# A decoder layer on one core: bias table read backwards by TensorE, first scores in four banks, loads moved, orders laid out anew

## The chip, the cores and the metric

The kernel runs on one core of a Trainium2 chip. The core has TensorE (matrix products into PSUM), VectorE, ScalarE and GpSimd, and SyncE, which here only issues DMAs. The metric is the device time of one execution in microseconds, taken as the median of several runs. Lower is better.

## The reference

The input x has 16 batches of 256 rows of 256 values; a context of the same shape comes with it. One layer is computed with three parts, each added to its own input:

```
x = x + attention(layernorm(x))          # 16 heads of 16; softmax(q k^T / 16) + bias table; then a layer norm with gamma, beta
x = x + mlstm(layernorm(x), ctx, ctx)    # 4 heads of 64; gates, running max, decay matrix; head norm
x = x + ffn(layernorm(x))                # 256 -> 1024 -> 256, silu(gate) * up, activations rounded to 8 bits, weights to -1, 0, 1
```

In the attention, `rel_bias_table[i - j + const]` is added to the probability of row i and column j **after** the softmax, so that its product with the values is separate from that of the probabilities: `out = softmax @ v + bias @ v`. The bias depends on i - j and the head alone (a Toeplitz matrix per head).

## The kernel before

**Stages.** The batches go in eight pairs. Each batch passes these steps: `p_*` (layer norm, turning x, projections of queries, keys and values), `s_*` (a first pass over the scores for each row's maximum), `a_*` (scores again, exponentials, products with the values, the bias product, norm), `m_*` (the mLSTM), `q_*` (norm and rounding of the FFN's input) and `f_*` (the FFN). The pipeline overlaps steps of neighbouring pairs: while one pair is in `m_*`, the next is in `p_*` and `s_*`. The FFNs of all batches run at the end.

**Orders.** No engine decides at run time. For each engine a table of slots (PE_SLOTS, ACT_SLOTS, DVE_SLOTS, POOL_SLOTS, SP_SLOTS) gives steps a key within a pair, PAIR_AT and FFN_AT give each pair and each FFN batch an offset, and `run` (L149) sorts steps by their sum. Each engine issues its steps in that order, and each step begins with the semaphore waits that it needs. A step that waits holds everything behind it on its engine. The unit of the keys means nothing to the chip; only the order does. The dictionary WEIGHTS (L53) hangs the work on the FFN weights (sum of magnitudes, mean, scaling, rounding) ahead of certain steps.

**Queries and keys.** A projection leaves TensorE in float32 in the bank `pbank`. ScalarE writes its bfloat16 part (L705), VectorE the remainder (L844), ScalarE the middle part (L708), GpSimd the low part (L617). Query and key parts (384 KB each) are saved to HBM in two DMAs (`p_save`, L510), and come back laid out by head as two stacks a batch: six DMAs of 192, 128 and 64 KB for heads 0 to 7 (`p_stack` k = 0, the low stack) and six for heads 8 to 15 (k = 1, the high stack). SP issues all of these.

**Scores.** `s_pair` makes four products, two heads with 256 rows, in the two banks `ps`; VectorE reduces them to maxima (L847). The next `s_pair` waits for that reduction (`s_max`). `a_pair` makes the scores again, in the two banks `pt`, and ScalarE takes their exponential (L721).

**The bias table.** `toep[p, h, c]` must hold the table of head h from an offset that falls with c and grows with p. The DMA (L482, 3072 KB in runs of 1536 bytes) brings it with an offset that grows with both, into the place of `x2` of later batches; ScalarE copies it with a step of -1 into `toep` (L701), as a part of the step `p_turn` of batch 0. After it the weights of the FFN (three of 1024 KB, L515) may be loaded to the same place, in SP's step `p_save` of batch 1. The bias product `a_bias` (L1069) streams `toep` as the moving operand, 32 instructions a step, four column tiles side by side.

**The start.** SP loads x of batches 0 and 1, the three attention weights, the gate weights, the bias table, then small vectors. TensorE waits for all three attention weights before its first instruction (L985). GpSimd sets rows 96 to 98 of both key stacks to 1.0 (`key_ones`, L574) in batch 0's `p_ln`, and waits for all small loads in batch 1's `p_ln`.

Of the kernel before, what the change touches and what calls it, by code (L numbers as in the profile page):

```python
# [7 lines left out]
F32 = mybir.dt.float32  # L8
# [6 lines left out]
P = 128  # L15
# [14 lines left out]
EARLY = 4  # L30
PAIRS = B // 2
# [21 lines left out]
WEIGHTS = {  # L53
    ("p_hat", 2, 0): ("sum", 0), ("p_turn", 2, 0): ("sum", 1), ("p_qk", 2, 0): ("sum", 2), ("p_qk", 2, 1): ("mean", 0),
    ("p_turn", 3, 0): ("scale", 0), ("p_qk", 3, 0): ("scale", 1), ("p_qk", 3, 1): ("scale", 2),
    ("p_ln", 4, 0): ("round", 0), ("p_qk", 4, 0): ("round", 1), ("p_qk", 4, 1): ("round", 2),
}

PAIR_AT = (-8495, 598975, 1204672, 1810351, 2416244, 3022195, 3627202, 4233323)
FFN_AT = (5435239, 5503696, 5581035, 5665365, 5729682, 5813597, 5896639, 5968449, 6061802, 6120284, 6187996, 6280063, 6338422, 6398914, 6484131, 6547960)  # L60
# [1148 lines left out]
```

## Time and profile before

| | |
|---|---|
| median of 3 runs | 727.7 us |
| lowest and highest | 723.18 and 734.94 us |
| the profiled execution's own time | 719.52 us |
| its span, first to last instruction | 717.5 us |
| mean granted TensorE clock | 0.927 |
| TensorE busy | 601.9 us (84%) |
| VectorE busy | 522.6 us (73%) |
| ScalarE busy | 502.1 us (70%) |
| GpSimd busy | 341.8 us (48%) |

Each busy time is the sum of an engine's instructions; engines work side by side, so shares do not add up to 100%. PE in a row is TensorE's products, PEld its weight loads, DVE is VectorE, ACT ScalarE, POOL GpSimd, SPq the DMA issues of SyncE. L with a number is a line of the kernel. L988 is the helper that issues every product, so its groups are told apart by the tiles they write and read. The clock is the granted share of 2.4 GHz.

### The profile page before, as it was taken

The numbers are of one execution on the slowest core, as the hardware profiler recorded it, in microseconds if no ns is written. First come the engines' busy times: TensorE is split into PE (matmuls) and PEld (weight loads), VectorE is DVE, ScalarE is ACT, GpSimd is POOL, SyncE is SP. The second block draws the span as 40 slices with busy tenths as digits, with TensorE's granted clock in tenths as the row PEclk, the third lists the DMA queues.
The fourth block names the chain that finished last, engine by engine and source line by source line (L and its number), as shares of the span: only waits on it lengthen the run. The fifth ranks groups of instructions, "written<-read, shape, count | busy, mean of one in ns | idle before, by whom it ended". The sixth has DMA issues, their size and how long they took to land.

```text
span 717.5 us, 13932 instructions
## 1 busy us (share of the span) xinstructions
PE 601.9 (84%) x4775; PEld 405.0 (56%) x4786; DVE 522.6 (73%) x1105; ACT 502.1 (70%) x790; POOL 341.8 (48%) x494
## 2 busy tenths in 40 slices
PE   2346888899999999999999999978897778696774
PEld 1224665567766766676676667656475335353442
DVE  2034676677889789789878978877753787779992
ACT  1424776676776876787678678756756889968784
POOL 6120124625746746674583776547447341423312
PEclk9586999999999999999999999999958779899897
DMA  9378635174354536317444542732201044434463
GB/s 204 82 184 234 169 106 126 42 198 112 75 173 119 142 110 181 95 48 209 115 110 128 164 110 78 190 93 62 98 18 36 9 127 103 104 88 112 105 151 103
DMA packets 109350, 84.60 MB, mean 118 GB/s; under 512 B 50240, under 2 KB 100576, under 8 KB 109280
## 3 DMA queue, kind: packets, MB, share of 16 engines
q1 hardware_dynamic: 109280, 83.71, 45.0%
q8 instruction: 38, 0.62, 0.4%
q14 instruction: 32, 0.26, 0.1%
HBM read 53.63 MB, written 19.17 MB: 101 GB/s over the span
## 4 chain that ended last, share of the span: by engine, by line
PE 54%; DVE 18%; issue 11%; ACT 7%; DMA 5%; SPq 2%; POOL 2%; POOLq 0%; DVEq 0%; ACTq 0%
PE po L988 16%; PE pbank L988 12%; PE ps L988 8%; PE pt L988 7%; PE mbank L988 6%; DVE qmax L847 4%; DVE toep L952 3%; DMA x<-in_L_attn_rel_bias_table 2%; PE mbank L993 2%; PE po L1008 2%; ACT toep L782 2%; DVE hmax L956 2%; DVE hsq L821 1%; ACT L663 1%; PE pbank L993 1%
## 5 line engine op out<-in xcount | busy, mean ns | idle before, releaser
L847 DVE TENSOR_REDUCE qmax<-ps 128x4 f32<-128x1024 f32 x128 | 155.9, 1218 | 62.6 <-PE ps L988 61.8
L721 ACT ACTIVATE probs<-pt 128x1024 f32<-128x1024 f32 x128 | 130.5, 1019 | 70.4 <-PE pt L988 70.4
L988 PE MATMUL ps<-qk 96*128 96x256 bf16 x512 | 80.7, 281 | 25.5 <-DVE qmax L847 15.1
L617 POOL TENSOR_TENSOR parts<-rest,parts 128x512 bf16<-128x512 f32 x32 | 37.8, 1181 | 106.8 <-ACT parts L708 106.8
L988 PE MATMUL pt<-qk 99*128 99x256 bf16 x512 | 79.4, 278 | 2.5 <-DMA qk<-mT 2.0
L988 PEld LDWEIGHTS ps<-qk 96*128 96x128 bf16 x512 | 46.9, 101 | 52.3 <-DVE qmax L847 21.6
L988 PE MATMUL po<-probs,vaug 128*32 128x256 f32 x1024 | 70.0, 391 | 0.8 <-ACT probs L721 0.7
L988 PE MATMUL mbank<-mqT,cT 64*128 64x256 f32 (+1 forms) x256 | 61.6, 363 | 6.6 <-DVE cmat L907 6.5
L988 PEld LDWEIGHTS mbank<-mqT,cT 64*128 64x128 f32 x256 | 44.8, 194 | 30.7 <-DVE cmat L907 14.9
L907 DVE SCALAR_TENSOR_TENSOR cmat<-mbank,cmat 128x384 f32<-128x384 f32 x64 | 35.1, 548 | 33.5 <-ACT cmat L764 18.4
L988 PEld LDWEIGHTS pt<-qk 99*128 99x128 bf16 x512 | 44.6, 99 | 26.1 <-issue 11.5
L643 POOL TENSOR_TENSOR qk<-qk,x 128x512 f32<-128x512 f32 x16 | 20.3, 1267 | 76.0 <-ACT qk L792 76.0
L988 PE MATMUL po<-cv,cmat 128*128 128x65 f32 x384 | 50.0, 292 | 1.4 <-issue 1.4
L988 PEld LDWEIGHTS po<-cv,cmat 128*128 128x128 f32 x384 | 49.1, 209 | 3.1 <-issue 2.9
L988 PE MATMUL pt<-wtern,qk 128*128 128x512 bf16 x121 | 34.8, 407 | 16.7 <-DVE toep L952 16.2
L988 PE MATMUL pbank<-xnT,wk 128*128 128x256 f32 x128 | 32.9, 402 | 17.3 <-DVE rest L844 17.0
L952 DVE TENSOR_TENSOR toep<-qk,pt 128x1024 f32<-128x1024 f32 x32 | 39.0, 1219 | 10.2 <-issue 5.2
L988 PE MATMUL ps<-wtern,qk 128*128 128x512 bf16 x124 | 35.9, 415 | 12.5 <-ACT qk L778 12.0
L844 DVE TENSOR_TENSOR rest<-pbank,parts 128x512 f32<-128x512 f32 x32 | 21.9, 685 | 33.3 <-ACT parts L705 33.1
L639 POOL TENSOR_SCALAR_AFFINE_SELECT cmat<-cmat 128x256 f32<-128x256 f32 x64 | 28.8, 461 | 35.8 <-DVE cmat L907 35.8
L782 ACT ACTIVATE toep<-toep,plus,hscale 128x1024 f32<-128x1024 f32 x32 | 38.7, 1233 | 6.8 <-DVE hscale L969 6.8
L763 ACT ACTIVATE cmat<-gwide,gcol 128x256 f32<-128x256 f32 x64 | 32.1, 501 | 14.5 <-PE po L988 13.4
(148 smaller groups left out, 1357.9 us busy)
## 6 DMA issues: line engine op xcount, KB each, us to landing
qk_parts<-parts SPq DMA_DIRECT2D x32, 384.0 KB, 3.4
qk<-qk_parts SPq DMA_DIRECT2D x64, 192.0 KB, 4.0
qk<-qk_parts SPq DMA_DIRECT2D x64, 128.0 KB, 3.9
gwide<-gmax_rows SPq DMA_DIRECT2D x16, 512.0 KB, 4.0
xin<-in_x SPq DMA_DIRECT2D x16, 256.0 KB, 3.0
qk<-qk_parts SPq DMA_DIRECT2D x64, 64.0 KB, 3.6
xres<-in_x SPq DMA_DIRECT2D x16, 256.0 KB, 3.0
cin<-in_ctx SPq DMA_DIRECT2D x16, 256.0 KB, 3.5
```

The costliest lines, as they stand in the source:

```text
L617: pool.tensor_tensor(parts[:, k, 2, :, :], rest[:], parts[:, k, 1, :, :], ALU.subtract).then_inc(p_lo, 1)
L639: pool.affine_select(out=low, in_=low, compare_op=ALU.is_ge, fill=0.0, base=0, pattern=[[0, 2], [1, P]], channel_multiplier=-1).then_inc(m ...
L643: pool.tensor_tensor(y[b % 2], y[b % 2], x2[:, b, :, :], ALU.add).then_inc(f_y, 1)
L721: act.activation(probs[k % RING][:].rearrange("p e t s -> p (e t s)"), pt[:].rearrange("p e t s -> p (e t s)"), ACT.Exp, scale=ATT_SCALE). ...
L763: act.activation(cmat[k][:, 0:S], gwide[:, u, k, :], ACT.Exp, bias=gcol[:, 0, u, k:k + 1], scale=-1.0).then_inc(m_dec, 1)
L782: act.activation(hround[k], gu[b % 2][:, k, :], ACT.Identity, bias=plus[:], scale=hscale[b % 2][:, k:k + 1]).then_inc(f_round, 1)
L844: dve.tensor_tensor(rest[:].rearrange("p k s -> p (k s)"), pbank[:], parts[:, k, 0, :, :].rearrange("p k s -> p (k s)"), ALU.subtract).the ...
L847: dve.tensor_reduce(view(qmax, [[1, 2], [H, TT]], 2 * k), ps[:], AX.X, ALU.max).then_inc(s_max, 1)
L907: dve.scalar_tensor_tensor(out=cmat[k][:], in0=mbank[:, 0:3 * P], scalar=DH ** -0.5, in1=cmat[k][:], op0=ALU.mult, op1=ALU.mult).then_inc( ...
L952: dve.tensor_tensor(gu[b % 2][:, k, :], gs[k], pup, ALU.mult).then_inc(f_gu, 1)
L988: return pe.matmul(o, l, r, start=start, stop=stop)
L993: last = pe.transpose(bank[:, kt * S + t * P:kt * S + (t + 1) * P], src(kt, t), identf[:])
```

## The change

1. **Table.** SP loads the table straight into `toep`, still with an offset that grows with p and c, in two halves (`t_load` k = 0 and 1) after batch 0 has begun. ScalarE's copy is gone. `a_bias` reads it with a step of -1 and waits for both loads.
2. **Scores of batch 0.** Odd `s_pair` steps of batch 0 use `pt` (idle then), even ones `ps`; a step waits for the reduction before the last one. `a_pair` of batch 0 waits for all eight.
3. **Start.** x of batch 1 is loaded behind the attention weights; each weight has its own semaphore, waited for where it is first used. `p_save` is two steps, one for queries and one for keys. The fill of 1.0 on GpSimd comes behind the last low part of batch 0.
4. **FFN weights.** Loads (`w_load`), sums, mean, scaling and rounding are steps of their own with keys of their own (the `..._ONCE` tables). The mean's product goes to `pbank` instead of `mbank`, ahead of batch 5's `p_turn`, which waits for VectorE to have read it.
5. **Orders.** All slot tables have new keys, and SHIFT moves single steps.

Orders that come out of the tables, SP's first steps (name, batch, k):

```
before: loads; p_load 2; p_save 0; p_stack 0 0; p_load 3; p_stack 0 1; p_save 1 (+ FFN weights); p_stack 1 0; s_rows 0; p_load 4; p_stack 1 1; p_save 2
after:  loads; p_load 2; p_save 0 0; p_save 0 1; p_stack 0 0; t_load 0; p_stack 0 1; p_save 1 0; p_load 3; p_save 1 1; t_load 1; p_stack 1 0; p_load 4;
        s_rows 0; w_load 0; p_stack 1 1; w_load 1; w_load 2; p_save 2 0; p_save 2 1
```

TensorE, and ScalarE and VectorE around the weights' steps:

```
TensorE before: ... p_qk 1 0; p_qk 1 1; s_pair 0 0; s_pair 0 1; ... s_pair 0 4; p_v 1; ... s_rows 0; p_qk 2 0; s_pair 1 0; s_pair 1 1; a_pair 0 0
TensorE after:  ... p_qk 1 0; s_pair 0 0; p_qk 1 1; s_pair 0 1; ... s_pair 0 3; p_v 1; s_pair 0 4; ... s_rows 0; p_qk 2 0; s_pair 1 0; s_pair 1 1; a_pair 0 0
TensorE after, pair 1: s_pair 3 5; a_values 2 1; a_pair 2 4; w_mean; s_pair 3 6; p_turn 5; a_bias 1 0; s_pair 3 7; m_turn_q 1; a_turn 2 0; m_gates 0; a_pair 2 5; p_qk 5 0
ScalarE after:  a_bcopy 0 1; w_sum 0; a_pair 1 0; a_copy 0 1; w_sum 1; w_sum 2; ... a_pair 2 4; m_hat 1; w_scale 0; w_scale 1; m_turn_q 1; w_scale 2; p_turn 5
VectorE after:  s_pair 3 5; w_mean; s_pair 3 6; s_pair 3 7; a_mix 2 0; s_parts 3; w_round 0; w_round 1; m_gates 0; m_scan 0; p_qk 5 0; w_round 2
```

The core of the diff:

```diff
-WEIGHTS = {
...
+PE_ONCE = [
+    (61208, "w_mean", 0),
+]
...
+ACT_ONCE = [
+    (40590, "w_sum", 0), (42116, "w_sum", 1), (42273, "w_sum", 2), (62320, "w_scale", 0), (62410, "w_scale", 1), (63378, "w_scale", 2),
+]
...
+DVE_ONCE = [
+    (61763, "w_mean", 0), (64285, "w_round", 0), (64979, "w_round", 1), (68440, "w_round", 2),
+]
...
+SP_ONCE = [
+    (5424, "t_load", 0), (14867, "t_load", 1), (24528, "w_load", 0), (24609, "w_load", 1), (25085, "w_load", 2),
+]
...
-def run(slots, ffn_slots, body):
-    work = [(slot + PAIR_AT[p], name, p if name in PAIR_STEPS else 2 * p + u, k) for slot, name, u, k in slots for p in range(PAIRS)]
-    work += [(slot + FFN_AT[b], name, b, k) for slot, name, k in ffn_slots for b in range(B)]
+def run(slots, ffn_slots, once, shift, body):
+    work = [(slot, name, 0, k) for slot, name, k in once]
+    work += [(slot + PAIR_AT[p] + shift.get((name, u, k, p), 0), name, p if name in PAIR_STEPS else 2 * p + u, k) for slot, name, u, k in slots for p in range(PAIRS)]
+    work += [(slot + FFN_AT[b] + shift.get((name, -1, k, b), 0), name, b, k) for slot, name, k in ffn_slots for b in range(B)]
...
+        def scores_of(b, k):
+            return pt if b == 0 and k % 2 else ps
...
-                    sp.wait_ge(p_lo, due(b, 2))
+                    sp.wait_ge(p_lo, due(b, 2, k + 1))
...
-                    for t in range(2):
-                        sp.dma_start(scratch[b % 2, t].rearrange("r (m p) s -> p r m s", p=P), parts[:, t, :, :, :]).then_inc(p_saved[b % 2], 16)
+                    sp.dma_start(scratch[b % 2, k].rearrange("r (m p) s -> p r m s", p=P), parts[:, k, :, :, :]).then_inc(p_saved[b % 2], 16)
...
+                elif name == "t_load":
+                    tab = a["L0_attn_rel_bias_table"]
+                    pitch = tab.shape[1]
+                    heads = slice(k * HALF, (k + 1) * HALF)
+                    rows = bass.AP(tab.tensor, k * HALF * pitch + pitch // 2 + 1, [[1, P], [pitch, HALF], [1, 3 * P]])
+                    sp.dma_start(toep[:, heads, :], rows).then_inc(toep_loaded, 16)
...
+                    if b == 0 and k == 1:
+                        pool.wait_ge(p_lo, 2)
+                        for i in range(2):
+                            pool.memset(ks[i][STACK:MROWS, :, :], 1.0).then_inc(kones, 1)
+                        pool.wait_ge(kones, 2)
...
-                    if b == 0:
-                        act.wait_ge(toep_loaded, 16)
-                        act.activation(toep[:], view(x2, [[3 * P, H], [-1, 3 * P]], EARLY * TT * D + 3 * P - 1), ACT.Copy).then_inc(toep_done, 1)
...
-                    dve.tensor_reduce(view(qmax, [[1, 2], [H, TT]], 2 * k), ps[:], AX.X, ALU.max).then_inc(s_max, 1)
+                    dve.tensor_reduce(view(qmax, [[1, 2], [H, TT]], 2 * k), scores_of(b, k)[:], AX.X, ALU.max).then_inc(s_max, 1)
...
-            pe.wait_ge(qkv_loaded, 16 * 3)
...
+                    if b == MEAN_AT:
+                        pe.wait_ge(wmean_done, 1)
...
-                    pe.wait_ge(s_max, due(b, HP, k))
+                    pe.wait_ge(s_max, due(b, HP, k if b else k - 1))
...
-                        pe.wait_ge(toep_done, 1)
+                        pe.wait_ge(toep_loaded, 32)
...
-                                last = mm(po[j * VW:(j + 1) * VW, 0, g * S:(g + 1) * S], both, toep[:, h, c:c + S], kt == 0, kt == TT - 1)
+                                last = mm(po[j * VW:(j + 1) * VW, 0, g * S:(g + 1) * S], both, view(toep, [[-1, S]], (h + 1) * 3 * P - 1 - c), kt == 0, kt == TT - 1)
```

## Rows read from the trace of the kernel before

**Rows 1.** Windows of a stage: engine busy us (x count), mean clock, DMA share, GB/s.

```profile
10.00:20.00 10.00, 3.10 (x8) 2.12 (x7) 0.00 (x0) 0.00 (x0) 4.83 (x6) 0.81 1.03 230
...
50.00:60.00 10.00, 6.50 (x22) 4.13 (x23) 4.39 (x4) 1.53 (x1) 2.21 (x5) 0.50 0.86 286
...
46.00:71.00 25.00, 14.80 (x55) 9.25 (x56) 12.05 (x17) 8.73 (x12) 3.88 (x9) 0.59 0.82 222
...
100.00:143.50 43.50, 35.32 (x322) 23.71 (x314) 30.54 (x53) 26.52 (x42) 22.84 (x37) 0.96 0.41 101
...
202.40:263.40 61.00, 58.84 (x534) 41.97 (x526) 51.80 (x116) 45.82 (x83) 38.82 (x58) 1.00 0.46 126
...
560.00:720.00 160.00, 115.90 (x617) 63.36 (x624) 124.47 (x242) 129.01 (x160) 45.94 (x50) 0.88 0.40 101
```

**Rows 2.** Chain of waits, 0 to 80 us: start us, us, what.

```profile
4.43 17.67 DMA x<-in_L_attn_rel_bias_table
```

**Rows 3.** Timeline of the start: start us, us, engine line op out<-in [idle before <-releaser].

```profile
6.51 6.96 POOL L577 MEMSET qk<- 3x4096 bf16 x2
...
9.60 3.50 PE L988 MATMUL pbank<-xnT,wq 128*128 128x256 f32 x8 [0.69 <-ACT xnT L698]
...
13.61 0.71 SPq L489 DMA_DIRECT2D onorm<-n_L_xattn_outnorm_weight  x1
...
22.12 5.32 ACT L701 ACTIVATE toep<-x 128x6144 f32<-128x6144 f32 x1 [12.57 <-DMA x<-in_L_attn_rel_bias_table]
25.02 0.22 POOL L582 TENSOR_TENSOR wg<-wg 128x16 f32<-128x16 f32 x1 [9.85 <-DMA onorm<-n_L_xattn_outnorm_weight]
27.35 0.58 ACT L705 ACTIVATE parts<-pbank 128x512 bf16<-128x512 f32 x1
...
35.77 0.97 SPq L510 DMA_DIRECT2D qk_parts<-parts  x2
...
39.48 0.67 SPq L499 DMA_DIRECT2D qk<-qk_parts  x1
...
46.42 0.67 PE L988 MATMUL ps<-qk 96*128 96x256 bf16 x4 [2.12 <-issue]
```

**Rows 4.** DMA issues, 0 to 70 us, then 50 to 66: KB, us to landing.

```profile
x<-in_L_attn_rel_bias_table SPq DMA_DIRECT2D x1, 3072.0 KB, 17.7
...
qk<-qk_parts SPq DMA_DIRECT2D x6, 192.0 KB, 5.0
...
qk<-qk_parts SPq DMA_DIRECT2D x2, 192.0 KB, 11.0
```

**Rows 5.** Timeline, first scores of batch 0 and 1.

```profile
47.13 1.23 DVE L847 TENSOR_REDUCE qmax<-ps 128x4 f32<-128x1024 f32 x1 [3.94 <-PE ps L988]
...
49.48 1.23 DVE L847 TENSOR_REDUCE qmax<-ps 128x4 f32<-128x1024 f32 x1 [0.53 <-PE ps L988]
...
56.37 3.62 PE L988 MATMUL pbank<-wv,xnT 128*128 128x256 f32 x8
...
70.93 0.60 PE L988 MATMUL ps<-qk 96*128 96x256 bf16 x4
...
73.88 1.97 PE L988 MATMUL pbank<-xnT,wk 128*128 128x256 f32 x8
```

**Rows 6.** Groups by form: xcount | busy us, mean ns | idle before.

```profile
L988 PE MATMUL po<-probs,vaug 128*32 128x256 f32 x1024 | 70.0, 391 | 0.8 <-ACT probs L721 0.7
...
L988 PE MATMUL po<-toep,vaug 128*32 128x256 f32 x512 | 30.9, 382 | 0.0
...
L721 ACT ACTIVATE probs<-pt 128x1024 f32<-128x1024 f32 x18 | 18.4, 1020 | 12.0 <-PE pt L988 12.0
L680 ACT ACTIVATE x<-x,plus,wscale 128x2048 f32<-128x2048 f32 x3 | 6.3, 2091 | 0.0
```

**Rows 7.** Timeline, batch 3 beside the weights' rounding.

```profile
128.53 1.22 DVE L832 TENSOR_SCALAR x<-x 128x2048 f32<-128x2048 f32 x1
...
131.67 3.34 PE L988 MATMUL pbank<-wv,xnT 128*128 128x256 f32 x8 [1.94 <-DVE rest L844]
```

More of the change, by code:

```diff
@@ L30 @@
 EARLY = 4
+MEAN_AT = 5
 PAIRS = B // 2
@@ L52 @@
 PAIR_STEPS = ("a_bias", "m_gates", "m_log", "m_scan", "m_cols")
-WEIGHTS = {
[L54 to L60, printed above, removed]
@@ L572, in _ @@
                                    pattern=[[-1, P]], channel_multiplier=1).then_inc(idents, 1)
-            def key_ones():
-                pool.wait_ge(p_rstd, 1)
-                for i in range(2):
-                    pool.memset(ks[i][STACK:MROWS, :, :], 1.0).then_inc(kones, 1)
-                pool.wait_ge(kones, 2)
             def gate_weights():
@@ L673, in body @@
             def body(name, b, k):
-                step, i = WEIGHTS.get((name, b, k), (None, 0))
-                if step == "sum":
-                    act.wait_ge(wloaded[i], 16)
-                    act.activation(wtern[:, i, :], wraw[i], ACT.Abs, accum_out=wabs[:, i:i + 1]).then_inc(wabs_done, 1)
-                elif step == "scale":
-                    act.wait_ge(wmean_done, 2)
-                    act.activation(wraw[i], wraw[i], ACT.Identity, bias=plus[:], scale=wscale[:, i:i + 1]).then_inc(wround, 1)
                 if name == "p_hat":
@@ L772, in body @@
                     act.activation(hsq[:], hh[:], ACT.Square).then_inc(m_hsq, 1)
+                elif name == "w_sum":
+                    act.wait_ge(wloaded[k], 16)
+                    act.activation(wtern[:, k, :], wraw[k], ACT.Abs, accum_out=wabs[:, k:k + 1]).then_inc(wabs_done, 1)
+                elif name == "w_scale":
+                    act.wait_ge(wmean_done, 2)
+                    act.activation(wraw[k], wraw[k], ACT.Identity, bias=plus[:], scale=wscale[:, k:k + 1]).then_inc(wround, 1)
                 elif name == "f_gate":
@@ L1011, in body @@
             def body(name, b, k):
-                if WEIGHTS.get((name, b, k), (None, 0))[0] == "mean":
-                    pe.wait_ge(wabs_done, 3)
-                    pe.wait_ge(ones_set, 1)
-                    mm(mbank[:, 0:3], onesf, wabs[:]).then_inc(wsum_done, 1)
                 if name == "p_turn":
@@ L1053, in body @@
                     pe.wait_ge(a_exp, due(b, HP, k))
+                    if b == 0 and k == 0:
+                        pe.wait_ge(s_max, HP)
                     for e in range(2):
```

207 lines of the change are left out of this document (115 added, 92 removed).

## The prediction

> **What bounds the kernel now.** I read the table by stage first [rows 1]. The columns are TensorE busy, weight loads, VectorE, ScalarE, GpSimd, then the granted clock. In a full pair of batches (202.4 to 263.4 us) TensorE is busy 58.84 of 61.00 us at clock 1.00 and VectorE 51.80: these stages are TensorE's, and only 2.16 us a pair is idle. In the last 160 us three engines share the work, TensorE busy 115.90, VectorE 124.47, ScalarE 129.01. The loose time is at the front: from 46 to 71 us TensorE is busy 14.80 us of 25 at a mean clock of 0.59 (from 50 to 60 us 0.50, the 1.2 GHz level), and from 100 to 143.5 us it is idle 8.2 us, where a steady pair's share would be 1.5.
>
> The chain of waits says why [rows 2]: its longest piece is one transfer of 17.67 us, the bias table's. The timeline shows what stands behind it [rows 3]: ScalarE turns the table round for 5.32 us. The first query projection leaves TensorE at 9.60 + 3.50 = 13.10 us, but its eviction stands behind the table's copy in ScalarE's order and starts at 27.35. Everything of batch 0 and 1 follows from that eviction. Once the pipeline is full, what is won at the front reaches the end one to one, for TensorE never catches up.
>
> **The change, part by part.**
>
> *The table's copy goes.* 27.35 - 13.15 = **14.2 us** off the path. The projection chain behind it keeps its rows and shifts: the last low part 35.77 -> 21.5, the first stack issue 39.48 -> 25 (each operand is now saved by itself, so one issue of two, half of 0.97 us, stays behind the last part), the first scores 46.42 -> 31.7. Waiting for each weight by itself, and loading x of batch 1 behind the weights, are taken at nothing: the first turn needs the normalised x of batch 0, which is ready just before the last weight, and batch 1's x is used some 15 us later.
>
> *GpSimd.* The two fills of 1.0, 6.96 us [rows 3], move behind the last low part: 21.5 to 28.5 us. The next low part is due some 0.3 us later, at 28.8, so nothing waits; if that cover goes, each us late delays batch 1's save by less than one. GpSimd also waits for all small loads. They landed at 25.02 [rows 3] behind the table; without it they are in by 18 at the latest (last issue over at 14.3, plus the 3.7 us that lie between the saves' issue and the stack's), and the first low part would be made by 19, when VectorE's next remainder asks for it. Zero.
>
> *Scores in four banks.* Now a step takes 49.48 - 47.13 = 2.35 us [rows 5]; with another bank it is VectorE's 1.23 plus 0.05. Eight steps: 8.6 us. But batch 1's key projection is moved behind the first score step; after an idle stretch such a group of eight takes 3.62 us, warm 1.97 [rows 5], and VectorE's order puts its remainder ahead of score step 1. So step 1 is reduced from 31.7 + 0.67 + 3.62 + 1.3 (eviction and remainder) = 37.3: seven times 1.28 make 46.3, batch 3's statistics, the small parts and their turn (2.3 together) 48.6, the next query projection, cold, 52. The engines would be ready for batch 1's first scores at **52**, against 70.93 [rows 5]: 19 us.
>
> *The table's halves on SP's queue.* This takes some of it back. SP issues, after batch 0's low stack: table half, high stack, save, x, save, table half, batch 1's low stack. Transfers start in the order of issue: the stack issued behind the weights took 11.0 us to land, against 5.0 otherwise [rows 4]. From about 31 us must pass 3.15 (both halves of 3072 KB) + 1.57 (two stacks of 768 KB) + 0.79 (two saves) + 0.26 MB = 5.8 MB. At the 222 GB/s of the stage with the same mix [rows 1] that is 26 us: batch 1's low stack lands at **57**, not 52. The ends: at the 286 GB/s of 50 to 60 us [rows 1] 20 us, so 52 binds; at the 178 GB/s of the whole table wait (3.15 MB in 17.67 us) 33 us, so 64. I take 57, since 222 is measured over both kinds of transfer: gain 70.93 - 57 = **13.9** (7 to 19). So the four banks are worth nothing in my sum; the queue hides them. By the Trainium skill (DMA: Bandwidth & Descriptors, Bandwidth) a 1 MB load runs at 341 GB/s; by it each half is 2.3 us shorter than at 230 GB/s, and most of the 5 us would come back. Here the table came at 230 GB/s, 10 to 20 us [rows 1], and the sum goes by the rows.
>
> *Weights later.* Their three transfers go behind batch 0's rows; batch 1's high stack then waits for 1 MB more, 4.7 us at 222 GB/s, and is needed four score steps (9.4 us) after the low one: hidden. The three sums of magnitudes, of the scaling's size, go from the empty front into ScalarE behind batch 0's last bias copy, also slack. The scaling (6.3 us in all [rows 6]) and the rounding (six of 1.22) leave pair 0. There the last rounding held VectorE's remainder, TensorE stood 1.94 us and then ran cold, 3.34 us [rows 7] instead of 1.97 [rows 5]: **3.3** goes, and I put **1** on the rest of the 6.7 us excess. They come back in pair 1. ScalarE scales two tensors ahead of the evicted turn of batch 1's queries, which the gates on TensorE wait for, with batch 5's projection behind them; VectorE rounds two ahead of the gate rows. Each such block is 4 to 5 us; TensorE has other work for part of it. Between 0 (VectorE has 9.2 us idle in a steady pair) and 6.3 (all of the scaling) I take **-3**. The mean's product waits for nothing late; batch 5's input turn waits for VectorE's two small operations right behind score step 5 of batch 3: 0.
>
> *The backward read.* 512 matmuls, 30.9 us busy, no idle before them [rows 6], so any slowdown is on the path. Forward reads of the same form cost the same, 391 against 382 ns. Nothing shows TensorE reading backwards; ScalarE's backward copy of 6144 columns took 5.32 us [rows 3], 0.87 ns a column, and forward it takes 1.02 us for 1024 and 2.09 for 2048 [rows 6], 1.0 ns each, so there a step of -1 is free. I take **0**; a gain is excluded because the forward read already keeps pace. The other end is one more access for each column, twice the time, +30.9.
>
> *New orders of the rest.* Within a pair mostly neighbours change places; ScalarE's changes of function table, counted in both orders, stay 12; SP waits once more per batch, for the first of two saves. Taken 0; gain at most the 2.16 us idle a pair, loss 1 us a pair.
>
> **Sum:** 13.9 + 3.3 + 1 - 3 = 15.2 us. The profiled execution is 719.5 us (span 717.5), 8.2 under the median of the runs; it would become 704.3, the median 727.7 -> **712.5**.
>
> **The rivals.**
> *The queue does not hold (B).* Halves at 286 GB/s or better, batch 1 starts at 52: 19 + 1.3 = 20.3 us, **707.4**. For it: the front's queue is empty from 25 us, and the weights passed at 286. Against: 1.5 KB rows of the table came at 230.
> *The new orders cost (C).* 1 us in each of seven pairs: **719.5**. For: TensorE is 96% busy, so a bad neighbour shows at once. Against: all swaps are by one or two steps.
> *The front's wait only changes its name (E).* The change does not do what it says for the first scores: the halves at 178 GB/s hold batch 1 to 64 us. Gain 7 + 1.3: **719.4**.
> *The backward read costs (D), the other side.* In sixteen bias steps of some 1.9 us TensorE reads at half rate: +30.9 - 15.2, **743**. It is slower than before from a factor of 1.5, and slower by over 2% from 2.0. For: no row of TensorE shows such a read. Against: ScalarE's.
>
> **How the numbers follow.** Chances: forecast 0.42, B 0.23, C 0.15, E 0.11, D 0.09. Over 2% faster is below 713.1 us (2% is about what a measurement of this kernel can tell). The forecast's own range is 707 to 718 and lies on either side of it, 0.27 faster; B gives 0.22, C and E the gains at their edge, 0.04: **0.53**. Slower: D at a factor of 2 or more and half of what lies near it, **0.07**. Within: 0.40. The range takes in B, C and E with their bounds, leaves out D and the outer tails: 703 to 724.
>
> **What would show it.** No table copy on ScalarE, and the first eviction at 13.2 us. First scores at 31 to 32. Score steps of batch 0 at 1.3 us. Batch 1's first scores at 57 with a DMA wait ahead of them (52 without one means B; 64, E). The po<-toep group at 382 ns and x512 (over 500, D). In pair 1 an idle of about 3 us ahead of the gates. A pair of 61.0 us afterwards (62: C). The forecast is wrong if the first eviction is late, if the po<-toep group grows, or if steady pairs change length by more than 0.5 us.

## The result: 31.9 us between the two traces, where the forecast had 15.2

The median went from 725.4 us (4 runs, 719.3 to 734.9) to **689.7 us** (4 runs, 687.5 to 690.3). The ratio is 0.953, 95% interval 0.946 to 0.960. The forecast was 712.5 with a range of 703 to 724: too slow by 23 us, and outside its range. The profiled execution of after took 687.5 us, span 685.7, where before had 719.5 and 717.5. So the two traces differ by 31.9 us and the medians by 35.8; what follows divides the 31.9, and the other 3.9 have no trace.

The page of the changed kernel, engines' busy time and the clock in 40 slices of 17.1 us:

```profile
PE 591.5 (86%) x4776; PEld 401.3 (59%) x4786; DVE 518.5 (76%) x1105; ACT 496.1 (72%) x789; POOL 341.0 (50%) x494
...
PEclk9777989999999999999999999999999888799996
```

Before, the same row read:

```profile
PEclk9586999999999999999999999999958779899897
```

TensorE's busy time fell by 10.4 us (601.9 to 591.5) although it does the same products. The second hint is in the clock rows: before has a dip (`58779`) in slices 30 to 34, some 520 to 610 us; after has 9s from slice 7 until its feed-forward part.

To see where the time went I cut both spans at the same events: VectorE's first maxima of batch 1 (`qmax<-ps`), ScalarE's first reading of the gates of pairs 0, 1, 5 and 6 ("gates p", `gate_a<-mbank`), and VectorE's first maximum of the feed-forward part (`hmax<-toep`), which comes 4 to 6 us behind its first product.

| stretch | before, us | after, us | gain |
|---|---|---|---|
| start to batch 1's first maxima | 71.57 | 56.41 | 15.2 |
| to gates 0 | 73.9 | 76.0 | -2.1 |
| gates 0 to 1 | 58.8 | 59.3 | -0.5 |
| gates 1 to 5, four full pairs | 244.6 | 238.3 | 6.3 |
| gates 5 to 6 | 61.2 | 55.9 | 5.3 |
| gates 6 to the first feed-forward maximum | 53.1 | 44.7 | 8.5 |
| feed-forward part | 154.4 | 155.2 | -0.7 |

Up to batch 1 the gain is what was forecast; up to gates 1 it is 12.6 us, where the forecast had 15.2. The 19.4 us from gates 1 on are what it had at nothing. The windows of the changed kernel, columns as in [rows 1] (busy us of TensorE, weight loads, VectorE, ScalarE, GpSimd, then mean clock, DMA share, GB/s), first the stage from 46 to 71 us, then gates 1 to 2, gates 5 to 6, gates 6 to the first feed-forward maximum, and the rest:

```profile
46.00:71.00 25.00, 17.10 (x101) 11.66 (x98) 11.59 (x18) 8.49 (x13) 3.72 (x6) 0.80 1.04 257
191.69:251.16 59.47, 58.10 (x536) 42.37 (x535) 51.69 (x117) 45.81 (x83) 39.05 (x58) 1.00 0.49 131
429.96:485.86 55.90, 52.52 (x502) 36.51 (x501) 49.05 (x109) 40.22 (x73) 33.86 (x48) 1.00 0.44 113
485.86:530.51 44.65, 35.13 (x303) 22.71 (x302) 25.79 (x74) 31.76 (x55) 29.05 (x40) 1.00 0.18 50
530.51:685.70 155.19, 115.50 (x607) 64.21 (x614) 123.05 (x239) 127.33 (x158) 45.13 (x48) 0.88 0.42 104
```

The last four of these, in the kernel before:

```profile
204.26:265.57 61.31, 59.15 (x535) 42.10 (x536) 52.08 (x117) 46.13 (x82) 38.82 (x58) 1.00 0.47 128
...
448.81:509.99 61.18, 54.82 (x504) 37.67 (x505) 49.13 (x110) 40.68 (x72) 33.70 (x48) 0.97 0.43 108
509.99:563.11 53.12, 46.00 (x299) 30.75 (x298) 25.76 (x75) 32.32 (x57) 31.16 (x46) 0.74 0.13 42
563.11:717.50 154.39, 112.99 (x608) 62.74 (x618) 122.67 (x237) 126.06 (x156) 43.33 (x43) 0.90 0.42 105
```

Three things are to be seen. In a full pair TensorE has the same instructions and is busy 1.05 us less, and idle 1.37 instead of 2.16 us. From gates 5 to 6 it is idle 3.4 instead of 6.4 us and busy 2.3 less; before has 3.4 us at 1.2 GHz in it and after none, so up to 1.7 of the 5.3 us can be the clock's. From gates 6 to the first feed-forward maximum VectorE's and ScalarE's work agrees to 0.6 us and GpSimd's to 2.1, but TensorE is busy 10.9 us less, at clock 1.00 instead of 0.74. One group shows the last most plainly, in that stretch, before and then after (behind the bar: busy us in all, mean ns of one):

```profile
L988 PE MATMUL po<-cv,cmat 128*128 128x65 f32 x48 | 10.5, 415 | 0.0
```

```profile
L1015 PE MATMUL po<-cv,cmat 128*128 128x65 f32 x48 | 5.7, 274 | 0.2 <-issue 0.2
```

In what follows, "time at 1.2 GHz" of a stretch is its length times (1 - mean clock) times 2: 53.12 x 0.26 x 2 = 27.6 us here, or 27.3 from the unrounded clock, and none in after.

### The profile page after: what moved, and what is told of

It is laid out like the page before. It is cut to its first block, busy times and chain, and to the rows that moved or that the text cites. A ratio compares the mean times of both kernels' runs of the same rounds, so it can differ in the third digit from the quotient of the medians.

```text
span 685.7 us, 13981 instructions
## 1 busy us (share of the span) xinstructions
PE 591.5 (86%) x4776; PEld 401.3 (59%) x4786; DVE 518.5 (76%) x1105; ACT 496.1 (72%) x789; POOL 341.0 (50%) x494
## 4 chain that ended last, share of the span: by engine, by line
PE 54%; DVE 24%; issue 9%; ACT 6%; DMA 3%; POOL 2%; SPq 1%; POOLq 0%; DVEq 0%; ACTq 0%
PE po L1015 15%; PE pbank L1015 11%; PE ps L1015 8%; PE pt L1015 8%; PE mbank L1015 6%; DVE qmax L863 5%; DVE toep L978 2%; DVE hsq L848 2%; PE mbank L1020 2%; PE po L1035 1%; DMA qk<-qk 1%; DVE cmat L923 1%; DVE xmax L953 1%; PE pbank L1020 1%; DVE rest L860 1%
## 5 line engine op out<-in xcount | busy, mean ns | idle before, releaser
L863 DVE TENSOR_REDUCE qmax<-ps 128x4 f32<-128x1024 f32 x124 | 150.8, 1216 | 40.6 <-PE ps L1015 39.6
L1015 PE MATMUL ps<-qk 96*128 96x256 bf16 x496 | 77.7, 280 | 20.4 <-DVE qmax L863 13.2
L1015 PE MATMUL pt<-qk 99*128 99x256 bf16 (+1 forms) x528 | 81.3, 277 | 3.7 <-DVE qmax L863 1.7
L1015 PEld LDWEIGHTS ps<-qk 96*128 96x128 bf16 x496 | 45.0, 101 | 43.2 <-DVE qmax L863 21.1
L1015 PE MATMUL mbank<-mqT,cT 64*128 64x256 f32 (+1 forms) x256 | 60.9, 359 | 8.4 <-DVE cmat L923 8.3
L1015 PEld LDWEIGHTS pt<-qk 99*128 99x128 bf16 (+1 forms) x528 | 47.3, 98 | 30.2 <-issue 14.4
L923 DVE SCALAR_TENSOR_TENSOR cmat<-mbank,cmat 128x384 f32<-128x384 f32 x64 | 35.3, 552 | 26.8 <-ACT cmat L785 17.1
L677 POOL TENSOR_TENSOR hrstd<-hvar,mhalf 128x8 f32<-128x8 f32 x16 | 26.9, 1679 | 40.5 <-DVE hvar L944 39.9
L1015 PE MATMUL po<-cv,cmat 128*128 128x65 f32 x384 | 45.2, 274 | 0.2 <-issue 0.2
L1015 PEld LDWEIGHTS po<-cv,cmat 128*128 128x128 f32 x384 | 44.3, 192 | 1.3 <-issue 0.4
L1015 PE MATMUL pbank<-wtern,qk 128*128 128x256 bf16 x256 | 38.2, 312 | 7.5 <-DMA qk<-qk 7.5
L726 ACT ACTIVATE parts<-pbank 128x512 bf16<-128x512 f32 x32 | 19.0, 594 | 35.2 <-PE pbank L1015 35.2
L1015 PE MATMUL pt<-wtern,qk 128*128 128x512 bf16 x126 | 35.3, 405 | 10.4 <-DVE toep L978 10.4
```

Source lines behind the costliest of these rows:

```text
L677: pool.tensor_tensor(hrstd[:], hvar[:], mhalf[:], ALU.pow).then_inc(m_hrstd, 1)
L726: act.activation(parts[:, k, 0, :, :].rearrange("p k s -> p (k s)"), pbank[:], ACT.Copy).then_inc(p_hi, 1)
L863: dve.tensor_reduce(view(qmax, [[1, 2], [H, TT]], 2 * k), scores_of(b, k)[:], AX.X, ALU.max).then_inc(s_max, 1)
L923: dve.scalar_tensor_tensor(out=cmat[k][:], in0=mbank[:, 0:3 * P], scalar=DH ** -0.5, in1=cmat[k][:], op0=ALU.mult, op1=ALU.mult).then_inc( ...
L1015: return pe.matmul(o, l, r, start=start, stop=stop)
```

## The experiments

The theories after the result were these. **O**: the new orders shorten the full pairs themselves and the stretch behind them. **F**: the earlier front gives more than its own 15 us, as what follows falls into place. **K**: in the last pairs it is TensorE's clock that counts, and the orders act through it. **S**: the save in two steps, which the forecast had counted only at the start, shortens every pair. A kernel with a number is a run of this list (there is no kernel 7); "new front" is everything in the change but the orders. Each kernel is compared with before; "pair" is the mean of the four from gates 1 to 5. All numbers but the ratio are from one profiled execution each, and how much of a stretch runs at 1.2 GHz can differ between executions of one kernel.

| kernel | ratio (95%) | batch 1 | gates 0 | pair | gates 5-6 | 6 to first FFN maximum (at 1.2 GHz) | FFN | span |
|---|---|---|---|---|---|---|---|---|
| before | 1 | 71.6 | 145.4 | 61.1 | 61.2 | 53.1 (27.3) | 154.4 | 717.5 |
| after | 0.953 (0.946-0.960) | 56.4 | 132.4 | 59.6 | 55.9 | 44.7 (0) | 155.2 | 685.7 |
| 1 old front, new orders | 0.996 (0.991-1.001) | 74.5 | 153.2 | 60.2 | 59.6 | 49.5 (13.7) | 152.9 | 714.9 |
| 2 new front, old orders | 0.990 (0.979-1.000) | 54.4 | 135.2 | 62.6 | 60.5 | 54.0 (27.3) | 155.9 | 719.0 |
| 3 two banks | 0.953 (0.946-0.960) | 57.9 | 133.5 | 59.6 | 56.0 | 49.4 (13.7) | 153.8 | 689.7 |
| 4 table behind stacks | 0.952 (0.943-0.960) | 50.8 | 130.6 | 59.5 | 55.7 | 48.6 (10.2) | 151.9 | 684.4 |
| 5 old orders in pairs 2 to 5 | 1.046 (1.036-1.056) | 55.4 | 132.2 | 69.9 | 72.4 | 51.6 (17.1) | 152.5 | 759.3 |
| 6 old orders from pair 2 | 1.014 (1.007-1.020) | 56.1 | 133.8 | 63.2 | 64.1 | 54.3 (30.7) | 151.2 | 729.0 |
| 8 before, 24 added products | 1.003 (0.999-1.008) | 72.2 | 148.8 | 61.1 | 62.2 | 48.5 (0) | 155.6 | 718.2 |
| 9 as 4, projection first | 0.960 (0.953-0.967) | 51.9 | 131.0 | 60.2 | 56.0 | 51.6 (20.5) | 153.0 | 691.8 |
| 10 after, one save | 0.963 (0.956-0.971) | 57.2 | 133.5 | 60.5 | 56.9 | 50.1 (17.1) | 153.5 | 695.5 |
| 11 before, two saves | 1.002 (0.997-1.007) | 72.1 | 145.9 | 60.9 | 59.1 | 55.2 (27.3) | 155.6 | 718.2 |
| 12 old TensorE order | one run | 55.0 | 132.8 | 60.9 | 63.3 | 50.7 (20.5) | 168.1 | 719.8 |
| 13 only TensorE's new | one run | 53.6 | 134.8 | 63.0 | 59.7 | 53.6 (23.9) | 161.8 | 723.6 |
| 14 old SyncE order | one run | 55.3 | 133.0 | 59.6 | 56.1 | 58.1 (41.0) | 155.7 | 700.2 |
| 15 old VectorE order | one run | 56.5 | 131.8 | 59.6 | 56.3 | 50.3 (13.8) | 163.1 | 703.9 |
| 16 old ScalarE order | one run | 55.4 | 134.9 | 59.6 | 57.2 | 54.6 (27.3) | 164.7 | 709.1 |

### The two halves of the change, each alone

Kernel 1 is the kernel before with the new slot tables and SHIFT; the loads, the table's copy and the weights' steps stay.

```diff
-    work = [(slot + PAIR_AT[p], name, ...
+    work = [(slot + PAIR_AT[p] + shift.get((name, u, k, p), 0), name, ...
```

> The kernel before with the new slot tables and shifts, and nothing else of the change: the table's copy on ScalarE, three weights waited for at once, two banks, the weights' work hung on the old steps. Theory O (the new orders themselves give what the forecast missed): steady pairs last 59.5 us instead of 61.1, the last pairs keep the clock at 1.00, about 16 us faster than before. Rival F (all comes from the front; later parts only fall into another phase of the clock): steady pairs 61.1 us, no faster than before.

Kernel 2 is the changed kernel with the old slot tables.

> The changed kernel with the old slot tables (the new steps keep their places, their keys put to the old scale), no shifts. Theory O: first scores at 32 us, steady pairs 61.1 us, some 16 us slower than the changed kernel, 14 to 20 faster than before. Rival F: within 3 us of the changed kernel.

Neither half does much: 0.996, with an interval that holds 1, and 0.990, whose interval just reaches it. Together they give 0.953. The rows of the table say why. Kernel 1 loses 7.8 us up to gates 0 (the new orders may fit only a front without the table's copy; no run shows it) and wins 10.4 us behind it. Its pairs came near what theory O said, but not the rest: 13.7 us at 1.2 GHz in the last pairs where O had none, and 2.6 us in the trace instead of 16. Kernel 2 wins 17 us up to batch 1 and 10 up to gates 0; then its clock falls in a full pair, which takes 66.68 us:

```profile
259.78:326.46 66.68, 65.12 (x535) 46.47 (x536) 52.58 (x117) 46.08 (x83) 38.97 (x58) 0.90 0.46 118
387.68:448.64 60.96, 58.96 (x535) 42.27 (x536) 52.04 (x117) 46.25 (x82) 38.83 (x58) 1.00 0.46 122
```

and its last pairs stay as before. It ends 33 us behind the changed kernel, where O had 16 and F under 3: both are wrong in size. So the change is not a sum of two gains. O holds for the full pairs at full clock (60.2 and 59.6 with the new orders, 61.1 in before and 61.0 to 61.5 in three of kernel 2's four), and F fails: the earlier front with the old orders ends at 719.0.

### The front: banks and queue

Kernel 3 keeps batch 0's scores in the two banks `ps`:

```diff
-            return pt if b == 0 and k % 2 else ps
+            return ps
...
-                    pe.wait_ge(s_max, due(b, HP, k if b else k - 1))
+                    pe.wait_ge(s_max, due(b, HP, k))
```

> The changed kernel with batch 0's scores in the two banks of ps alone, each step waiting for the reduction of the one before. Forecast's claim (the queue hides the four banks): batch 1's first scores stay at 56 us and the time within 1 us of the changed kernel. Rival: eight steps of 2.35 instead of 1.13 to 1.28 us move the turn of the maxima from 49.7 to 56 or more, batch 1's first scores to 60, 4 to 5 us slower.

Batch 1 comes 1.5 us later (neither the forecast's 0 nor the rival's 4), gates 0 1.1 us, and the ratio is the same. The four banks are worth nothing that can be measured, as forecast.

Kernel 4 moves the table's halves behind the stacks of their batch:

```diff
-    (5424, "t_load", 0), (14867, "t_load", 1), ...
+    (8000, "t_load", 0), (17000, "t_load", 1), ...
```

> The changed kernel with each half of the table issued behind the stack that it stood ahead of. Theory Q (the queue sets batch 1's first scores): they move from 56 to 52 or 53 us, and the time falls by 3 us. Rival: they were set by the engines, or the gain is given back before the pairs are full; time unchanged within 1 us.

Batch 1's first maxima come at 50.75 instead of 56.41 us: the halves on SyncE's queue did hold them, as the forecast said, though the last wait ahead of them in after is not on a DMA by the profile (2.25 us, "issue"). But of these 5.7 us only 1.75 are left at gates 0, and nothing in the median. The waits of TensorE from there to the first bias step name one that after does not have (us in total, times, longest):

```profile
PE pt L1015 <- DMA qk<-mT: 4.4, 1, 4.4
```

The table has to land sometime. In SyncE's order of kernel 4 its second half is now right ahead of batch 0's maxima, which `a_pair 0 0` waits for (start us, us of issuing):

```profile
45.59 0.42 SPq L572 DMA_DIRECT2D toep<-in_L_attn_rel_bias_table  x1
46.06 0.58 SPq L505 DMA_DIRECT2D xin<-in_x  x1
46.69 2.37 SPq L547 DMA_DIRECT2D qk<-mT  x3
```

In after the half was issued at 39.87 and the maxima at 50.56, and TensorE did not wait for them: they took 5.4 us to land there and 8.6 in kernel 4. The wait is moved, not removed.

Kernel 9 is kernel 4 with batch 1's key projection ahead of the first score step:

```diff
-    (7404, "s_pair", 0, 0), (7862, "p_qk", 1, 1), ...
+    (7404, "s_pair", 0, 0), (7403, "p_qk", 1, 1), ...
```

> e4 (each table half behind the stack) with batch 1's key projection again ahead of batch 0's first score step, while that waits for the stack. Theory: the projection's 3.4 us leave the path, batch 1's first scores come at 48 us instead of 50.7, and the time is 2 to 3 us under e4's. Rival: already in e4 the gain at the front was given back before the pairs were full (5 us earlier at batch 1's first scores, 2 at the end), so nothing is left: within 1 us of e4.

Neither theory holds: batch 1's maxima come 1.1 us later than in kernel 4, not earlier, and the kernel is slower. The slot holds in every pair, and with this one swap each full pair is 0.7 us longer and the last pairs have 20.5 us at 1.2 GHz instead of 10.2. The medians are 4.6 us apart (694.0 and 689.4, ratios 0.960 and 0.952 with intervals that overlap), the traces 7.4.

### The orders in the middle

Kernel 5 takes the old orders for pairs 2 to 5 alone, kernel 6 for pair 2 on and for the feed-forward part.

> The changed kernel with the old keys for the steps of pairs 2 to 5 and the new ones for the rest (front, pairs 0 and 1, the last two pairs, the FFN). Theory S (the new order shortens a full pair by itself): pairs between gates 2 and 5 last 61.1 us instead of 59.6, the rest as in the changed kernel, 6 us slower than it. Rival L (the gain is in the last pairs and the clock only): within 2 us of it.

> The changed kernel with the old keys for every step from pair 2 on, the FFN too: front, pairs 0 and 1 in the new order. Theory S with D (the old order of the last two pairs lets TensorE's clock fall to 1.2 GHz for 20 to 30 us and the new does not): against e5 a further 8 to 12 us, of which most in the stretch from gates 5 to the first FFN, 114 us long instead of 101 to 105. Rival: the drain is 105 us or less in the old order too, and its length is chance.

Both are slower than before, and both expectations missed: kernel 5 was to lose 6 us or under 2 against the changed kernel and loses 72, and kernel 6, which was to be slower than it, is 27 us faster. In kernel 6 the two stretches at its border (gates 0 to 1 and 1 to 2) take 72.7 and 69.6 us, so the border between two orders costs more than the orders differ. Kernel 5 says nothing of a full pair: even between gates 2 and 3, where TensorE's groups come in the same order in both and kernel 6 takes 61.2 us, it takes 66.5, at clock 0.90; why is not shown. The later ones of kernel 6, behind its border, do: 61.4 and 60.8 us (from 337.2 to 398.7 to 459.5), the length of before. That agrees with O. Its last pairs have 30.7 us at 1.2 GHz, as the theory had it.

### One save or two

Kernel 10 issues both saves of `p_save` in one step again, at the place of the second; kernel 11 splits them in the kernel before and gives the first a place of its own ahead.

```diff
-                    sp.dma_start(scratch[b % 2, k]..., parts[:, k, :, :, :]).then_inc(p_saved[b % 2], 16)
+                    for t in range(2):
+                        sp.dma_start(scratch[b % 2, t]..., parts[:, t, :, :, :]).then_inc(p_saved[b % 2], 16)
```

> The changed kernel with both saves of a step issued together at one place instead of at two. Theory A (the split save is what shortens the full pair by its last 0.6 us and the last-but-one stretch by 3.6 us, as the difference between the old front with the new order, 60.2 and 59.6 us, and the changed kernel, 59.6 and 55.9 us, suggests): full pairs 60.2 us, gates 5 to gates 6 59 to 60 us, some 1.2 GHz time again before the first feed-forward product, span 692 to 696 us. Theory B (where the save is issued has no part in it; the old front's later start had): full pairs 59.6, gates 5 to 6 56 us, span 685 to 688 us.

> The kernel before with the split save alone. Theory A: full pairs 60.5 instead of 61.1 us, gates 5 to 6 57 to 60 us instead of 61.2, span 710 to 714 us. Theory B: nothing, 61.1 and 61.2 us, span 716 to 718 us.

One save costs 8.4 us (698.1 against 689.7). The traces differ by 9.8: 0.9 us in each of the four full pairs (60.5 instead of 59.6), 1 us from gates 5 to 6, and 5.5 us in the last pairs, where 17.1 us at 1.2 GHz come back:

```profile
192.87:253.69 60.82, 58.23 (x536) 42.26 (x535) 52.02 (x117) 45.77 (x83) 39.00 (x58) 1.00 0.51 128
...
491.83:541.98 50.15, 42.58 (x303) 27.52 (x302) 25.48 (x75) 31.89 (x55) 28.90 (x40) 0.83 0.15 44
```

In the pair, TensorE is busy as in after (58.23 against 58.10) and idle 2.59 instead of 1.37 us. In the kernel before the same split gives 0.2 us a pair, 2.1 us from gates 5 to 6, loses them again in the next stretch, and comes out at 1.002. S is right in the changed kernel and wrong in the other; its 3.6 us for gates 5 to 6 were too much (1.0).

### One engine's order at a time

Kernels 12, 14, 15 and 16 put back the order of one engine in the changed kernel (TensorE, SyncE, VectorE, ScalarE), kernel 13 those of all but TensorE. Each is a single execution. The core of the edit, here kernel 12's:

```diff
+OLD_PAIRS, OLD_FFN, OLD_ENGINES = (0, 1, 2, 3, 4, 5, 6, 7), True, ('PE',)
...
+    old, old_ffn = (globals()["OLD_" + e + "_SLOTS"], globals()["OLD_" + e + "_FFN"]) if e in OLD_ENGINES else (slots, ffn_slots)
```

> The changed kernel with TensorE's order as before in all pairs and in the feed-forward part; the other engines' orders stay new. Theory A (TensorE's own order shortens the pair, since it is the engine that is busy 97% of it): full pairs 61 us or more, span 705 us or more. Theory B (the order of the other engines does, by what comes free when): full pairs 59.6 to 60 us, span 686 to 692 us.

> The changed kernel with TensorE's new order and all other engines' orders as before. Theory A: full pairs 59.6 to 60 us. Theory B: full pairs 61 us or more. If both this and the run before it are at 61 or more, the orders only work together.

> The changed kernel with the SP queue's order alone as before. Theory A (each engine's order fits only the others of its own set): full pairs over 61 us and a span over 700 us. Theory B (the SP queue's order has slack of its own, as its transfers are issued well ahead of their use): full pairs 59.6 us, span 686 to 690 us.

> The changed kernel with VectorE's order alone as before. Theory A: full pairs over 61 us, span over 700 us. Theory B (VectorE has slack): 59.6 to 60 us, span 686 to 692 us.

> The changed kernel with ScalarE's order alone as before. Theory A: full pairs over 61 us, span over 700 us. Theory B (ScalarE has slack): 59.6 to 60 us, span 686 to 692 us. ScalarE makes the exponentials that TensorE's next products read, so A is likelier here than for the other two.

One full pair each of kernel 12, kernel 13 (its last, at full clock) and kernels 14, 15 and 16:

```profile
194.03:254.96 60.93, 58.93 (x536) 42.20 (x535) 50.40 (x117) 45.72 (x84) 38.80 (x58) 1.00 0.46 127
```

```profile
387.89:448.51 60.62, 58.36 (x536) 42.24 (x535) 52.92 (x117) 45.77 (x82) 39.12 (x58) 1.00 0.47 124
```

```profile
192.04:251.48 59.44, 58.09 (x536) 42.36 (x535) 51.63 (x117) 45.78 (x84) 38.98 (x58) 1.00 0.49 131
```

```profile
195.79:255.50 59.71, 58.17 (x536) 42.42 (x535) 51.62 (x117) 45.86 (x83) 38.98 (x58) 1.00 0.47 131
```

```profile
194.22:253.68 59.46, 58.15 (x536) 42.27 (x535) 51.36 (x117) 45.84 (x83) 39.11 (x58) 1.00 0.48 131
```

The second column, TensorE's busy time, parts them. In the pairs at full clock it is 58.9 to 59.2 us with TensorE's old order (before, kernels 2 and 12) and 58.1 to 58.4 with its new order (after, kernels 10, 13 to 16), whatever the other engines do. On the mean of four pairs it is 59.05 in before and 58.13 in after. So about 0.9 us of the 1.6 a pair lies in the sequence of TensorE's own products. (The profile models where a product ends, and the busy time is as good as that model; the pairs' lengths are measured.)

The starts and ends of the products show where. In the four pairs TensorE goes some 300 times from one group of products to another. Between groups whose stationary operand has 96 to 128 rows and 128 columns the next mostly starts 0.16 us before the last one's end; where one of the two is narrower (64 rows, or 48, 32 or 4 columns) it is 0.07 us, and after a wait there is no overlap. The longer overlap occurs 130 times in before and 132 in kernel 12, both with TensorE's old order, and 147 times in after and in kernel 13, with the new; a start behind a wait 25, 25, 12 and 19 times. A projection of queries in before, behind a narrow operand, and one in after, behind a wide one (start us, us, engine, line):

```profile
264.46 1.05 PE L988 MATMUL mbank<-cT,wg 128*4 128x256 f32 x16
265.43 1.99 PE L988 MATMUL pbank<-xnT,wq 128*128 128x256 f32 x8
```

```profile
250.74 0.61 PE L1015 MATMUL pt<-qk 99*128 99x256 bf16 x4
251.18 1.89 PE L1015 MATMUL pbank<-xnT,wq 128*128 128x256 f32 x8
```

The rest is idle time: 1.2 to 1.5 us in kernels 14 to 16, as in after (1.4 to 1.5), and 1.6 to 2.6 in kernels 1, 10, 12 and 13, which lack either the save's own wait for each half, or TensorE's order, or all the others'. Theory A of kernel 12 came near (60.9, span 719.8). Kernel 13 fits neither of its theories: three pairs take 60.6 to 60.8 us, and one takes 69.9 at clock 0.85. Any one of SyncE, VectorE and ScalarE has the slack to go by its old order in a full pair; theory B of these three runs holds there.

It doesn't hold at the ends, and their spans (700.2, 703.9 and 709.1) are those of theory A. These three lose 14 to 23 us in all: VectorE's 4.7 us between gates 0 and 1, 5.6 in the last pairs and 7.9 in the feed-forward part, ScalarE's 9.9 in the last pairs and 9.5 in the feed-forward part, SyncE's 13.5 in the last pairs, nearly all of its loss.

### The clock in the last pairs

Kernel 8 is the kernel before with products nobody reads, put where its clock is low:

```diff
+FILLED_IN, FILLS = (12, 13), 3
...
+                    if b in FILLED_IN:
+                        pe.wait_ge(p_vaug, B)
+                        for i in range(FILLS):
+                            mm(pbank[:], identb[:], wtern[:, 0, 0:512])
                     pe.wait_ge(m_c, due(b, NH, k))
```

> The kernel before with 24 extra products (bfloat16, 128 by 512, results not used, into the free bank pbank) in TensorE's order, three ahead of each head step of batches 12 and 13; some 5 us more work for TensorE at the high clock. Theory D (the drain is slow because the clock falls there): the clock stays at 1.00 over a good part of 520 to 563 us, the stretch from gates 5 to the first FFN is shorter than 114 us or no longer in spite of the added work. Rival: the clock has no part in it, and the stretch grows by up to 5 us.

```profile
514.12:562.60 48.48, 39.42 (x324) 24.27 (x322) 25.48 (x74) 31.42 (x55) 29.77 (x42) 1.00 0.15 46
```

The 27.3 us at 1.2 GHz are gone, and the stretch takes 48.48 us instead of 53.12 **with 24 products more in it** (x324 against x299; the added ones are up to 6.5 us of its busy time). That is K, by intervention. As a whole the kernel gained nothing (1.003). Its profile had lost 3.4 us up to gates 0, with 10.2 us at 1.2 GHz instead of 3.4 from batch 1 on, a stretch that the edit doesn't touch, and loses 1.0 us from gates 5 to 6 and 1.2 in the feed-forward part. Whether the gain of the last pairs is there in the median of its runs too stays open.

Kernel 14 gives the second test, unplanned. It has TensorE's order of after, and from gates 6 on the two run alike for 13.6 us. First after:

```profile
485.86:499.46 13.60, 9.89 (x102) 5.93 (x101) 7.99 (x23) 10.19 (x21) 7.08 (x8) 1.00 0.30 94
499.46:530.51 31.05, 25.24 (x203) 16.78 (x202) 17.80 (x52) 21.57 (x35) 21.97 (x33) 1.00 0.12 30
```

Then kernel 14:

```profile
486.38:499.98 13.60, 10.01 (x103) 6.01 (x102) 8.11 (x23) 10.30 (x21) 7.16 (x8) 1.00 0.30 94
499.98:544.52 44.54, 42.77 (x203) 27.38 (x201) 17.40 (x53) 21.29 (x35) 21.77 (x32) 0.54 0.09 21
```

The same 203 products then take 31.05 us in the one and 44.54 in the other, where TensorE runs at a mean of 0.54, nearly all at the lower level; the busy times of VectorE, ScalarE and GpSimd agree within 0.4 us. Its idle time there is smaller (1.8 against 5.8 us), so no wait explains it. The group shown above, `po<-cv,cmat` x48, takes 415 ns in kernel 14 as in before.

In all kernels but 8 this stretch follows one line: 44.7 us plus about 0.34 us for each us at 1.2 GHz (after 44.7 with 0, kernel 4 48.6 with 10.2, kernel 3 49.4 with 13.7, before 53.1 with 27.3, kernel 14 58.1 with 41.0), within 1.3 us. The order has no visible part in it: kernel 16, with TensorE's new order, has the 27.3 us of before and takes 54.6. Kernel 8 lies 3.8 us above the line, with the added products in it. At the lower level a group takes up to twice as long (eight `pbank<-xnT,wk` 3.58 us from 32.61 in after, 1.89 in its full pairs); that the factor is below 0.5 would follow from TensorE being idle for part of the stretch, which no run isolates. So by this line the 8.5 us here are the clock's. Kernel 8, the one direct test, shows 4.6 of them with its added work still in the stretch. What makes the clock fall in one kernel and not in another is not settled. In the kernel before TensorE is busy half of the time, and then the clock falls:

```profile
516.79:520.19 3.40, 1.72 (x10) 1.17 (x10) 0.56 (x1) 2.33 (x7) 3.18 (x3) 1.00 0.66 234
520.19:523.59 3.40, 3.40 (x24) 2.05 (x23) 1.44 (x5) 3.22 (x8) 2.52 (x6) 0.66 0.04 11
```

But kernel 14 had been busy 10.01 of 13.60 us before its fall, hardly different from after's 9.89. Kernels 3, 4, 9 and 10 differ from after in one or two small things each and have 10 to 20 us at 1.2 GHz.

A rival is left open here: that the dip belongs to the execution and not to the kernel. Only one execution of each was traced, and after's is the fastest of its four. Its mean clock is 0.949, that of the other three 0.933 to 0.946; 0.933 is 22 us more at 1.2 GHz somewhere in the span, in an execution that is 2.9 us slower. So it is not shown that after keeps the clock in its last pairs every time, nor that each small edit brings the dip.

The Trainium skill (TensorE: Matmul & The Clock Gate, Terms) puts the penalty of throttled time at about that time times one minus the granted share, which for 1.2 of 2.4 GHz is 0.5. The rows of this stretch give 0.34, and they decide.

## Why the prediction was wrong

**The front** came as written. The first eviction started at 13.41 (forecast 13.2; 27.35 in [rows 3]), the low stack was issued at 24.46 (25), and the first scores ran at 31.80 (31.7):

```profile
13.41 0.60 ACT L726 ACTIVATE parts<-pbank 128x512 bf16<-128x512 f32 x1 [3.87 <-PE pbank L1015]
13.64 0.22 POOL L609 TENSOR_TENSOR wg<-wg 128x16 f32<-128x16 f32 x1 [3.16 <-DMA onorm<-n_L_xattn_outnorm_weight]
21.94 6.96 POOL L647 MEMSET qk<- 3x4096 bf16 x2
24.46 0.66 SPq L529 DMA_DIRECT2D qk<-qk_parts  x1
...
31.80 1.01 PE L1015 MATMUL ps<-qk 96*128 96x256 bf16 x4 [3.68 <-issue]
```

GpSimd's fill ended at 28.90 and held nothing up. Batch 1's first scores came at 55.78, forecast 57 with ends of 52 and 64. The table's halves took 10.8 us each to land beside the stacks, so no run shows them at the 341 GB/s that the prediction puts beside its sum (where a half would be 2.2 us shorter than at 230, not 2.3). Gain 15.2, forecast 13.9. The DMA wait that the forecast put ahead of them is not named by the profile (2.25 us, "issue"); kernel 4, where they run at 49.65, shows that the halves held them. Rival B (52) was reached only there, and E did not occur.

**The backward read** costs nothing, so rival D falls:

```profile
L1015 PE MATMUL po<-toep,vaug 128*32 128x256 f32 x512 | 30.9, 382 | 0.0
```

It is the row of [rows 6] to the digit: 382 ns and 30.9 us.

**Weights later** came out near the forecast. The idle ahead of the gates is there, 2.17 us behind ScalarE (forecast 3), and the cold projection of batch 3 is gone (1.89 us instead of 3.34, without the 1.94 us ahead of it):

```profile
129.57 1.05 PE L1015 MATMUL mbank<-mqT,wg 128*4 128x256 f32 x16 [2.17 <-ACT mqT L761]
```

These are the gates of pair 0, in the time of pair 1's scores, so the forecast's 3.3 + 1 us and its -3 fall into one stretch, from ScalarE's first exponential of batch 1 (99.40 and 87.74) to gates 0. It took 46.0 us before and 44.6 after: 1.4 less, where the terms sum to 1.3, although TensorE's clock there is 0.92 instead of 0.96. That the sum agrees so well is in part luck, as the clock's share in it was not forecast.

**"What is won at the front reaches the end one to one"** fails. The stretch between, from batch 1's first maxima to that exponential, grew by 3.5 us (27.8 to 31.3) at clock 0.89 instead of 1.00, and gates 0 to 1 by 0.5. All kernels with the new front reach batch 1 between 50.8 and 57.9 us and gates 0 between 130.6 and 135.2, without following one another (50.8 to 130.6, 54.4 to 135.2, 57.9 to 133.5). Up to gates 1 the gain is 12.6 us, not 15.2.

**The step that failed is "New orders of the rest: taken 0; gain at most the 2.16 us idle a pair".** It measured 6.3 us in four full pairs and 5.3 from gates 5 to 6, of which up to 1.7 can be the clock's. The bound was wrong as well as the value: it took TensorE's busy time as fixed, and 0.9 of the 1.6 us a pair came out of that busy time. The same paragraph counted the save in two steps as one more wait a batch; it is worth 8.4 us in the changed kernel (kernel 10). In the full pairs the orders alone give 3.9 of the 6.3 us (kernel 1). The prediction named what would show it wrong, "if steady pairs change length by more than 0.5 us": they changed by 1.6.

**A term that was missing: the clock in the last pairs**, 8.5 us. The forecast read the clock at the front [rows 1] and not from 510 to 563 us, where its own profile had 0.74. Nothing in it could have said that the dip would vanish, but its 27.3 us at 1.2 GHz bound what could come, at the 0.34 us each that was measured since: 9 us. With it the range would have reached down to 694; to hold 690 the orders' term had to be open too.

**The sum, closed:** 15.2 - 2.1 - 0.5 + 6.3 + 5.3 + 8.5 - 0.7 = 31.9 us (from the unrounded terms), against 15.2 forecast for front and weights, 0 for the rest. Front and order do not add: alone they are worth 1.0% and 0.4%, together 4.7%.

## What to carry to other kernels

Where a change lays out the orders of a full pipeline anew, "only neighbours change places" prices nothing: the swap of two neighbouring steps in every pair moved the medians of this kernel by 4.6 us (with intervals that overlap), and issuing two saves together by 8.4. The bound for such a term is not the idle time of the busy engine, since its busy time moves with the order of its own instructions. Read the granted clock of every stage where the bounding engine is idle for a third of the time; each us at the lower level has a price that the trace shows. One trace of each kernel does not say whether a dip comes with the edit or with the execution, so trace several before a gain is put down to it. And mixing two orders at a border cost more here than the orders differ, so a partial revert of orders is no measure of them.

## What the runs showed of the hardware

- TensorE's moving fp32 operand read with a step of -1 costs the same as forward: 382 ns and 382 ns for 128x256, 512 times each.
- The same 203 products took 31.05 us at a mean clock of 1.00 and 44.54 at 0.54, and up to there the two executions had been alike to 0.12 us of TensorE's busy time in 13.6 us.
- Twenty-four added products of 512 columns made a stretch 4.6 us shorter, at a mean clock of 1.00 instead of 0.74 (kernel 8).
- With its old order TensorE is busy 0.8 us longer in a full pair (58.95 against 58.13, kernel 12 and after), at full clock and with the same products. A group next to one with a narrower stationary operand (64 rows, or 48, 32 or 4 columns) mostly starts 0.07 us before its end, between groups of 96 to 128 rows and 128 columns 0.16, and eight projection products take 1.99 and 1.89 us.
- With half of the table (1536 KB) issued 1.1 us ahead of the small transfers of the maxima (8 KB each) on the same queue, TensorE waited 4.4 us for these (kernel 4); they took 8.6 us to land, 5.4 in after.
